# Macaron block: first FFN's up products of both halves ahead of Hadamard, W2 passes moved to VectorE

## What was changed

The order of the first FFN changes: five up tiles of half 1 come ahead of the first Hadamard products and a sixth between them; the last two come behind half 0's down products, and half 0's four attention transposes behind those. The W2 passes, the low parts of the transformed W2 and the first two W1/W3 splits move from GpSimd to VectorE. Half 1's first normalization moves to ScalarE. Five more slots for gated tiles lie over the raw W1/W3 buffer (three) and over the projection's splits (two), whose splitting therefore moves behind half 1's down products. The raw W1/W3 buffer has six slots instead of four, and the W2 load is issued later.

```diff
...
 HIDDEN_SLOTS = NC + 1
+EARLY_UPS = 6
+W13_RAW_SLOTS = 6
+RAW_HIDDEN, PROJ_HIDDEN = 3, 2
 GATE_BUFS = 3
-POOL_W13_SPLITS = 2
-WARM_UP, WARM_UP_AFTER_T = 10, 2
+WARM_UP, WARM_UP_AFTER_T = 10, {1: 2, 3: 3}
...
         up, t = [tiles("up", 0, b, NC) for b in range(B)], [tiles("t", n, 1 - n) for n in range(B)]
-        return (tiles("t", 0, 0) + up[0][:6] + t[0][:2] + up[0][6:7] + t[0][2:] + up[0][7:] + tiles("had", 0, 0)
-                + up[1][:1] + tiles("down", 0, 0) + up[1][1:4] + alternate(t[1], up[1][4:]))
+        had = tiles("had", 0, 0)
+        return (tiles("t", 0, 0) + up[0][:6] + t[0][:2] + up[0][6:7] + t[0][2:] + up[0][7:]
+                + up[1][:EARLY_UPS - 1] + had[:2] + up[1][EARLY_UPS - 1:EARLY_UPS] + had[2:]
+                + tiles("down", 0, 0) + up[1][EARLY_UPS:] + t[1])
...
-W2S_SPLITS_AFTER = {("up", 0, 0, 5): (0, 1), ("up", 0, 0, 6): (2, 3)}
+NORMS_AFTER = {("up", 0, 0, 4): (0, 1), ("up", 0, 0, 5): (2, 3)}
+MIXES_AFTER = {("up", 0, 0, 4): 0, ("up", 0, 0, 5): 1, ("up", 0, 0, 7): 2,
+               ("up", 0, 1, 0): 3, ("up", 0, 1, 1): 4, ("up", 0, 1, 2): 5}
+W2S_SPLITS_AFTER = {("up", 0, 1, 3): (0, 1), ("up", 0, 1, 4): (2, 3)}
 ATT_SPLITS_AFTER = {("down", 0, 0, 1): (0,), ("down", 0, 0, 2): (1, 2), ("down", 0, 0, 3): (3,),
-                    ("up", 0, 1, 1): (4,), ("up", 0, 1, 2): (5,), ("up", 0, 1, 3): (6,)}
+                    ("up", 0, 1, 6): (4,), ("loc", 0, 0, 1): (5,), ("val", 0, 0, 0): (6,)}
...
-    _, _, b, c = s
-    return c if b == 0 else (NC if c == 0 else c - 1)
+    _, f, b, c = s
+    if b == 0:
+        return c
+    if f == 0:
+        return NC + c if c < EARLY_UPS else c - EARLY_UPS
+    return NC if c == 0 else c - 1
...
-        raw = sb("w13_raw", [P, B * P * sum(range(1, NT + 1))])
-        w13_raw = raw[:, 0:4 * 2 * KD * P].rearrange("p (r n) -> p r n", r=4)
+        with nc.sbuf_tensor("w13_raw", [P, W13_RAW_SLOTS * 2 * KD * P], F32) as raw:
+            w13_raw = raw[:, :].rearrange("p (r n) -> p r n", r=W13_RAW_SLOTS)
+        HID_RAW = sb("hidden_T_over_w13_raw", [P, RAW_HIDDEN, 2, S], F32R)
+        logits0 = sb("logits", [P, P * sum(range(1, NT + 1))])
         with nc.sbuf_tensor("w2_raw", [P, 2, NC * D], F32) as w2_raw:
...
         WE = sb("expand_split", [P, 2, KD * EXPAND_COLS], F32R)
+        with nc.sbuf_tensor("hidden_T_over_proj", [P, PROJ_HIDDEN, 2, S], F32R) as HID_PROJ:
+            pass
         WP = sb("proj_split", [P, EXP // P, 2, D], F32R)
...
-            at = P * (b * sum(range(1, NT + 1)) + sum(range(1, i + 1)))
-            return raw[:, at:at + (i + 1) * P]
+            at = P * sum(range(1, i + 1))
+            return (raw if b else logits0)[:, at:at + (i + 1) * P]
-            return (first_w13_lo, c + 1) if c < POOL_W13_SPLITS else (w13_lo, c - POOL_W13_SPLITS + 1)
+            return w13_lo, c + 1
+        def hidden(slot):
+            if slot < HIDDEN_SLOTS:
+                return HID[:, slot]
+            slot -= HIDDEN_SLOTS
+            return HID_RAW[:, slot] if slot < RAW_HIDDEN else HID_PROJ[:, slot - RAW_HIDDEN]
...
             if kind == "up":
-                return HID[:, gate_slot(s), part, :]
+                return hidden(gate_slot(s))[:, part, :]
             if kind == "loc":
...
             kind, f, b, i = s
-            if kind == "up" and b == 1 and i > 0:
+            if kind == "up" and f == 0:
+                if HIDDEN_SLOTS <= gate_slot(s) < HIDDEN_SLOTS + RAW_HIDDEN:
+                    eng.wait_ge(*w13_split(NC - 1))
+                if b == 1 and i >= EARLY_UPS:
+                    eng.wait_ge(*filled(("down", 0, 0, NT - 1)))
+            elif kind == "up" and b == 1 and i > 0:
                 eng.wait_ge(*filled(("down", f, 0, NT - 1)))
...
             def load_w13(c):
-                if c >= 4:
-                    sp.wait_ge(*w13_split(c - 4))
-                sp.dma_start(w13_raw[:, c % 4], w13_d[c]).then_inc(w13_in[c], 16)
+                if c >= W13_RAW_SLOTS:
+                    sp.wait_ge(*w13_split(c - W13_RAW_SLOTS))
+                sp.dma_start(w13_raw[:, c % W13_RAW_SLOTS], w13_d[c]).then_inc(w13_in[c], 16)
                 load_x(0, t)
-            load_w13(0)
-            load_w13(1)
-            sp.dma_start(w2_raw[:, 0], w2_d).then_inc(w2_in, 16)
-            load_w13(2)
-            load_w13(3)
+            for c in range(4):
+                load_w13(c)
             for t in range(NT):
                 load_x(1, t)
+            for c in range(4, W13_RAW_SLOTS):
+                load_w13(c)
+            sp.dma_start(w2_raw[:, 0], w2_d).then_inc(w2_in, 16)
+            for c in range(W13_RAW_SLOTS, NC):
+                load_w13(c)
             sp.dma_start(gb[:], gb_d).then_inc(gb_in, 16)
             sp.dma_start(pos[:, 0:1], pos_d.to_broadcast([P, 1])).then_inc(pos_in, 16)
-            for c in range(4, NC):
-                load_w13(c)
...
                 nc.gpsimd.tensor_tensor(rstd[:, c], ve[:, c], minus_half[:, 0:2], ALU.pow).then_inc(rstd_ready, 1)
-            for n in range(POOL_W13_SPLITS):
-                pool.wait_ge(w13_hi, n + 1)
-                nc.gpsimd.tensor_tensor(W13[:, n, 1], w13_raw[:, n], W13[:, n, 0].bitcast(F32),
-                                        ALU.subtract).then_inc(first_w13_lo, 1)
-            pool.wait_ge(w2_in, 16)
-            for stage in range(3):
-                h = 1 << stage
-                src = w2_raw[:, stage % 2].rearrange("p (g two r) -> p g two r", two=2, r=h * D)
-                dst = w2_raw[:, 1 - stage % 2].rearrange("p (g two r) -> p g two r", two=2, r=h * D)
-                if stage:
-                    pool.wait_ge(w2_mixed, 2 * stage)
-                nc.gpsimd.tensor_tensor(dst[:, :, 0], src[:, :, 0], src[:, :, 1], ALU.add).then_inc(w2_mixed, 1)
-                nc.gpsimd.tensor_tensor(dst[:, :, 1], src[:, :, 0], src[:, :, 1], ALU.subtract).then_inc(w2_mixed, 1)
-                if stage == 1:
-                    reciprocal_roots("ffn0", 1)
-            for n in range(NC * D // SPLIT):
-                pool.wait_ge(w2s_hi, n + 1)
-                r = slice(n * SPLIT, (n + 1) * SPLIT)
-                nc.gpsimd.tensor_tensor(w2s[:, 1, r], w2_raw[:, 1, r], w2s[:, 0, r].bitcast(F32),
-                                        ALU.subtract).then_inc(w2s_split, 1)
+            reciprocal_roots("ffn0", 1)
             pool.wait_ge(rel_ready, 1)
...
                 act.wait_ge(w13_in[c], 16)
-                nc.scalar.activation(W13[:, c, 0], w13_raw[:, c % 4], ACT.Copy).then_inc(w13_hi, 1)
+                nc.scalar.activation(W13[:, c, 0], w13_raw[:, c % W13_RAW_SLOTS], ACT.Copy).then_inc(w13_hi, 1)
+            def normalize_second(t):
+                s = ("t", 0, 1, t)
+                n = stat("ffn0", 1) * NT + t
+                act.wait_ge(shift_ready, 1)
+                act.wait_ge(*filled(("t", 0, 0, t)))
+                nc.scalar.activation(normed[:, t], X[:, 1, t], ACT.Identity, scale=rstd[:, n:n + 1],
+                                     bias=shift[:, t:t + 1]).then_inc(normed_ready, 1)
             def split_w2s(n):
-                if n == 0:
-                    act.wait_ge(w2_mixed, 6)
+                act.wait_ge(w2_mixed, 6)
                 r = slice(n * SPLIT, (n + 1) * SPLIT)
...
                     m = n - N_EXPAND_SPLITS
+                    act.wait_ge(*filled(("down", 0, 1, NT - 1)))
                     dst = WP[:, 2 * m:2 * m + 2, 0, :]
...
                     nc.scalar.activation(HADR[:], had, ACT.Copy).then_inc(had_ready, 1)
+                for t in NORMS_AFTER.get(s, ()):
+                    normalize_second(t)
                 for n in W2S_SPLITS_AFTER.get(s, ()):
...
                         act.wait_ge(*filled(("av", 0, 0, KD - 1)))
+                    else:
+                        act.wait_ge(att_split, N_EXPAND_SPLITS + N_PROJ_SPLITS)
                     nc.scalar.activation(PT[:, 0, 0:i + 1, i * P:(i + 1) * P],
...
                 dve.wait_ge(w13_hi, c + 1)
-                nc.vector.tensor_tensor(W13[:, c, 1], w13_raw[:, c % 4], W13[:, c, 0].bitcast(F32),
+                nc.vector.tensor_tensor(W13[:, c, 1], w13_raw[:, c % W13_RAW_SLOTS], W13[:, c, 0].bitcast(F32),
                                         ALU.subtract).then_inc(w13_lo, 1)
+            def mix_w2(n):
+                stage, odd = n // 2, n % 2
+                h = 1 << stage
+                src = w2_raw[:, stage % 2].rearrange("p (g two r) -> p g two r", two=2, r=h * D)
+                dst = w2_raw[:, 1 - stage % 2].rearrange("p (g two r) -> p g two r", two=2, r=h * D)
+                if n == 0:
+                    dve.wait_ge(w2_in, 16)
+                if stage and not odd:
+                    dve.wait_ge(w2_mixed, 2 * stage)
+                nc.vector.tensor_tensor(dst[:, :, odd], src[:, :, 0], src[:, :, 1],
+                                        ALU.subtract if odd else ALU.add).then_inc(w2_mixed, 1)
+            def split_w2s(n):
+                dve.wait_ge(w2s_hi, n + 1)
```

(54 more changed lines are left out.)

## What the kernel has to compute

```python
def ffn(x, W1, W2, W3):                    # x: (2, 512, 256), hidden width H = 1024
    hidden = silu(x @ W1.T) * (x @ W3.T)
    hidden = fwht(hidden)                  # Walsh-Hadamard over H, scaled by 1/sqrt(H)
    return hidden @ W2.T

x = x + 0.5 * ffn(layernorm(x), W1, W2, W3)
x = x + attention_block(layernorm(x), ...) # adds its own input: x + out
x = x + 0.5 * ffn(layernorm(x), W1, W2, W3)
```

## Where the time went without the edit

| | before |
|---|---|
| time, median of 2 runs | 213.56 us (213.19 to 213.93) |
| profiled execution: time, span | 213.61 us, 211.5 us |
| TensorE (PE) busy | 199.6 us, 94% |
| VectorE (DVE) busy | 135.9 us, 64% |
| ScalarE (ACT) busy | 97.0 us, 46% |
| GpSimd (POOL) busy | 56.3 us, 27% |

### One profiled run, no edit

The page is one execution under the profiler, slowest core; times in us unless marked ns, Lnnn a source line. Parts: engine busy times, 40 slices in busy tenths (PEclk is TensorE's granted clock), DMA queues, the critical chain, the costliest instruction groups (busy, mean ns, idle before and its releaser), DMA issues.

```text
span 211.5 us, 3127 instructions
## 1 busy us (share of the span) xinstructions
PE 199.6 (94%) x1128; PEld 172.0 (81%) x1128; DVE 135.9 (64%) x295; ACT 97.0 (46%) x192; POOL 56.3 (27%) x46
## 2 busy tenths in 40 slices
PE   7899369999999999999699999999999999999995
PEld 2587248889988879988489889998888999888994
DVE  3699999974459874388978694865765511344511
ACT  2555226669247456255687860343555300344300
POOL 3699563700556900019900000101000000000000
PEclk9999787999999999999999999999999999999999
DMA  6951000070000002000020000000000011000011
GB/s 203 381 183 51 0 3 0 10 315 3 0 0 0 3 0 50 0 3 0 2 50 0 3 2 0 0 3 0 0 5 0 0 50 33 20 0 0 3 50 50
DMA packets 4654, 7.80 MB, mean 37 GB/s; under 512 B 800, under 2 KB 2976, under 8 KB 4384
## 3 DMA queue, kind: packets, MB, share of 16 engines
q1 hardware_dynamic: 4208, 7.21, 10.1%
q10 hardware_dynamic: 432, 0.39, 0.6%
HBM read 6.03 MB, written 1.05 MB: 33 GB/s over the span
## 4 chain that ended last, share of the span: by engine, by line
PE 83%; DVE 9%; DMA 3%; issue 2%; SPq 1%; ACT 1%; DVEq 0%; ACTq 0%
PE ring L880 50%; PE acc L880 30%; DMA w_raw<-w_in 3%; DVE w_split L634 3%; DVE hidden_T L729 2%; PE acc L911 2%; DVE gated L723 1%; PE acc L979 1%; DVE normed_T L756 1%; DVE affine_T L742 1%; DVE bn L655 1%; SPq L372 0%; DVE residual L794 0%; SPq L367 0%; ACT w_split L489 0%
## 5 line engine op out<-in xcount | busy, mean ns | idle before, releaser
L880 PE MATMUL ring<-normed_T,w_split 128*128 128x512 f32 (+1 forms) x396 | 95.1, 398 | 5.2 <-DVE gated L723 5.1
L880 PEld LDWEIGHTS ring<-normed_T,w_split 128*128 128x128 f32 x396 | 74.3, 196 | 21.5 <-DVE gated L723 6.0
L514 ACT ACTIVATE gated<-ring 128x512 f32<-128x512 f32 (+1 forms) x44 | 24.3, 558 | 50.1 <-PE ring L880 49.8
L880 PEld LDWEIGHTS acc<-w_split,hidden_T 128*128 128x128 f32 x384 | 46.7, 192 | 0.3
L880 PE MATMUL acc<-w_split,hidden_T 128*128 128x256 f32 x384 | 46.8, 283 | 0.0
L723 DVE TENSOR_TENSOR gated<-gated,ring 128x512 f32<-128x512 f32 (+1 forms) x44 | 27.8, 635 | 26.6 <-PE ring L880 24.4
L729 DVE TENSOR_TENSOR hidden_T<-gated,hidden_T 128x512 fp32r<-128x512 f32 x36 | 28.6, 795 | 5.2 <-ACT hidden_T L521 4.9
L521 ACT ACTIVATE hidden_T<-gated 128x512 fp32r<-128x512 f32 x36 | 22.6, 627 | 15.8 <-DVE gated L723 15.3
L794 DVE TENSOR_TENSOR residual<-residual,acc 128x256 f32<-128x256 f32 x24 | 10.1, 419 | 28.1 <-PE acc L880 28.0
L419 POOL TENSOR_TENSOR rstd<-var_eps,minus_half 128x4 f32<-128x4 f32 x5 | 5.5, 1096 | 38.9 <-DVE var_eps L664 38.9
L634 DVE TENSOR_TENSOR w_split<-w_raw,w_split 128x512 fp32r<-128x512 f32 x6 | 12.2, 2025 | 1.6 <-ACT w_split L489 1.6
(11 more groups left out here) (76 smaller groups left out, 187.7 us busy)
## 6 DMA issues: line engine op xcount, KB each, us to landing
w_raw<-w_in SPq DMA_DIRECT2D x8, 256.0 KB, 4.6
w_raw<-expand_in SPq DMA_DIRECT2D x1, 1152.0 KB, 5.1
w_raw<-w_in SPq DMA_DIRECT2D x1, 1024.0 KB, 7.0
out<-residual SPq DMA_DIRECT2D x8, 128.0 KB, 1.7
residual<-x_in SPq DMA_DIRECT2D x6, 128.0 KB, 6.6
w_raw<-proj_in SPq DMA_DIRECT2D x1, 512.0 KB, 6.0
normed<-normed SPq DMA_DIRECT2D x4, 128.0 KB, 2.2
residual<-x_in ACTq DMA_DIRECT2D x2, 128.0 KB, 3.0
```

Of the source, the lines that this page charges most:

```text
L514: nc.scalar.activation(gated[:, n % GATE_BUFS, 0:w], ring_bank(s)[:, 0:w], ACT.Silu if s[0] == "up" else ACT.Gelu).then_inc(act_ready, 1)
L880: return nc.tensor.matmul(out, stationary, moving, start=start, stop=stop)
```

## Measured

Change in run time: +0.79%.

The changed kernel takes 215.4 us (median of 43 runs, 212.86 to 217.79) against 213.4 us for the kernel before (42 runs). The ratio is 1.0079, 95% interval 1.0055 to 1.0102: slower by about 0.8%. The profiled execution (214.47 us) has a span of 212.7 us against 211.5.

What follows compares the result with a forecast made beforehand. The prediction took TensorE to be held by VectorE in the first FFN's up products. Its terms, -8.5 + 4.5 + 1 + 0.7 = -2.3 us, gave 211.0 us, range 207.4 to 214.5.

Steps and rivals of the forecast that it cites:

- the up tiles' loss: First FFN's up products: TensorE's idles for VectorE gates and the slower tiles behind them, about 8.5 us, come back nearly whole.
- GpSimd's passes stretched VectorE: First FFN: gates were late because a weight split took 2.87 us during GpSimd's W2 passes, against 0.68 with GpSimd quiet.
- the bunched transposes cost a wait of 4 to 5 us: Before half 0's query-key product, which needs all four low parts: TensorE idles 4 to 5 us, 4.5 in the sum.
- the low clock behind it costs 1 us: Behind the idle at half 0's attention transposes: a lower clock may follow, counted as 1 us.
- 0.7 us on these moved splits: First weight splits on VectorE and the two later projection splits: together they cost about 0.7 us.
- a way to about 216 us: Strongest way to the other side: VectorE's passes starve TensorE by 3 us, low clock for 10 us; no separate chance given.

## Looking back

### Why the prediction was wrong

The main cause of the outcome: the change won 7.8 us ahead of half 0's query-key product, the attention block's first, and gave back 9.0 us behind that point. Of these, 7.0 come from the four attention transposes: bunched behind the last up tile, they leave TensorE idle 4.67 us, and the lower clock behind the idle costs 2.35 us more. Bunching the transposes alone, in the kernel before, cost 4.9 us; putting one down product between them and the query-key product in the changed kernel took it from 215.4 to 210.1 us.

- **That the up tiles' loss comes back: right, and nearly of the size forecast.** I counted 8.5 us; up to where the query-key product could begin, 7.8 came back. TensorE's waits for gates went from 5.1 us to none, and the first up product began at 8.63 us instead of 9.37, where I had counted a delay. These 0.7 us need not be the change's: variants of the changed kernel that are the same up to there began it between 8.69 and 10.91. One wait of 1.04 us is new, for W2's last low parts within half 0's first down product, and I had not counted it.
- **That GpSimd's passes stretched VectorE: right.** The splits took 0.68 us each instead of 2.0 on average. With the passes back on GpSimd and all else as changed the kernel took 225.6 us, and VectorE's 128x512 operations with both inputs in SBUF ended about half a microsecond behind the GpSimd pass that they met. The Trainium skill's page "SBUF — State Buffer" says, in the section on the two separate sides, that VectorE and GpSimd lock a shared pair of ports for a whole instruction, the other one blocked meanwhile, and that a VectorE operation with two SBUF inputs falls under it; those ends agree, and so does a gate with one input in PSUM that took 0.67 us during a pass.
- **That the bunched transposes cost a wait of 4 to 5 us: right, with some luck in the size.** It measured 4.67 us. The rows of the other half, from which it was read, give more: there the transposes ended at 98.35 us and the last low part at 104.30, 5.95 us later, and the prediction does not say why it took 4 to 5.
- **That the low clock behind it costs 1 us: this step failed.** It cost 2.35 us there. The half clock (1.2 GHz) did not end with the idle: it was granted until 80 us, over 5.2 us of products; the six of the query-key product took 2.90 us instead of 1.62. The traces of before had the size: behind its 3.33 us idle a tile took 1.6 us more and the next, behind an idle of 1.78 us, 1.8 us more; the prediction counts both in its 8.5 us and still puts 1 us here. Keeping TensorE busy with products of zeros during the unchanged wait brought the kernel from 215.4 to 212.8 us, about that term by itself, and the stretch behind the wait back to its length before (13.99 us against 13.96).
- **What was missing: the same place in the other half.** Ahead of half 1's query-key product TensorE waited 1.93 us in the kernel before; the projection split that the change moved there stands on VectorE between the gates and the transposes' low parts (0.68 us), the wait became 2.44 us, and in the profiled execution the clock fell behind this one too, for another 1.43 us. I had put 0.7 us on these moved splits without the clock. That the split is what lengthened the wait is read from the order of VectorE's rows, it was not tried alone.

With the measured sizes the sum is -7.8 + 4.7 + 2.35 + 0.5 + 1.4 = +1.2 us, the difference of the two spans, against -2.3 in the prediction. Of the 3.5 us between them 2.8 are the low clock, 3.8 us at two places where 1 was counted. The medians lie 2.0 us apart; the changed kernel's profiled execution took 0.9 us less than its median. From 213.56 us the prediction's sum gives 211.3; it states 211.0.

The prediction also named a way to about 216 us: VectorE starves TensorE by 3 us, and the idle brings the low clock for 10 us. It came near the measured time with half of its mechanism: VectorE did not starve TensorE, but the low clock came, for about 10 us in all. That is an estimate from the granted clock of the stretches, 6.8 us behind the first idle and 3.4 behind the second.

### What to carry to other kernels

Price a wait of TensorE with the slow work behind it: here 4.67 us of idleness cost 7 us, and cut to 1.7 us it cost no clock. When tiles are reordered to remove one wait, look at what the moved tiles used to stand between; a stage's last product that is followed by a chain through ScalarE and VectorE wants one independent product behind it, and one of 2.9 us was enough here to keep the clock up (1.7 us of the wait stayed). Move one thing at a time: with two products ahead and the scores moved as well the kernel gained 3.5 us, with one product ahead and the scores left in place 5.3.

### What the runs showed of the hardware

Whether an idle of about 2.5 us lowers the granted clock varied. Idles of 2.44, 2.47 and 2.77 us ahead of half 1's query-key product, in the changed kernel, with one down product ahead and with the passes back on GpSimd, had a low clock behind them; idles of 2.45 and 2.53 us at the same place, with the wait filled and with two products ahead, had none, nor had 1.90 and 1.93 us in the old order. All were single profiled executions, so what tells them apart stays open. The Trainium skill's page "TensorE: Matmul & The Clock Gate" gives, in its part on what is actually happening, two states, 1.2 and 2.4 GHz; the granted clock of 0.50 and 1.00 in the stretches agrees.

Run times of the changed kernel go with the granted clock: nine runs at a mean of 0.991 or 0.992 took 212.86 to 213.62 us, six at 0.984 took 214.28 to 214.84, and the 28 at 0.976 or 0.968 took 214.47 to 217.79. The first group is level with the kernel before (213.4 us), the others are 0.9 to 4.4 us slower.
